# Filler products around a first norm, a norm split into token pairs, and a moved transpose of maxima

**Profile.** The page is one execution under the profiler, slowest core; times in us unless marked ns, Lnnn a source line. Parts: engine busy times, 40 slices in busy tenths (PEclk is TensorE's granted clock), DMA queues, the critical chain, the costliest instruction groups (busy, mean ns, idle before and its releaser), DMA issues.

```text
span 472.5 us, 7131 instructions; the slowest of 8 cores (465.0 to 472.5 us)
## 1 busy us (share of the span) xinstructions
PE 425.4 (90%) x2653; PEld 202.3 (43%) x2653; DVE 333.2 (71%) x663; ACT 269.7 (57%) x476; POOL 165.0 (35%) x187
## 2 busy tenths in 40 slices
PE   1699999999868999988888888899899999999996
PEld 1348746657334322221212122123355566556655
DVE  5854475845787889999999999966564954344435
ACT  2574255276354467888888888896536222322240
POOL 2997826993416100201012010165032322322240
PEclk9988888888888788999999999999999999999999
DMA  7992000000101124100000000000000000000002
GB/s 223 292 278 61 1 0 1 1 0 1 45 1 33 44 70 107 42 1 24 8 18 26 1 24 9 18 1 2 0 2 1 0 1 2 1 1 0 1 0 90
DMA packets 16597, 16.95 MB, mean 36 GB/s; under 512 B 2865, under 2 KB 15026, under 8 KB 16562
## 3 DMA queue, kind: packets, MB, share of 16 engines
q1 hardware_dynamic: 16418, 16.39, 12.4%
q10 hardware_dynamic: 144, 0.10, 0.1%
HBM read 12.16 MB, written 1.05 MB: 28 GB/s over the span
## 4 chain that ended last, share of the span: by engine, by line
PE 73%; ACT 11%; DVE 11%; issue 3%; POOL 1%; DMA 1%; SPq 0%; DVEq 0%; ACTq 0%; POOLq 0%
PE bank L1126 38%; PE bank L1410 12%; ACT r L1070 9%; PE bank L1398 9%; PE bank L1230 4%; PE bank L1140 2%; DVE r L1560 2%; DVE r L1681 2%; PE bank L1420 2%; PE bank L1309 1%; DVE row_max L1774 1%; DVE xT L1580 1%; DVE bn L1541 1%; DMA x_tok<-in_L_attn_x_dram 1%; PE bank L1184 1%
## 5 line engine op out<-in xcount | busy, mean ns | idle before, releaser
L1070 ACT ACTIVATE r<-bank 128x512 f32<-128x512 f32 x256 | 130.9, 602 | 19.0 <-PE bank L1398 18.9
L1774 DVE TENSOR_REDUCE row_max<-bank 128x1 f32<-128x512 f32 x224 | 136.1, 680 | 1.6 <-PE bank L1309 0.6
L1398 PE MATMUL bank<-q_stack,k_stack 64*128 64x512 f16 x256 | 74.8, 385 | 13.9 <-ACT r L1070 12.5
L1309 PE MATMUL bank<-k_stack,q_stack 64*128 64x512 f16 x256 | 78.8, 395 | 1.9 <-DVE row_max L1774 1.0
L1410 PE MATMUL bank<-r 128*32 128x512 f32 x512 | 68.8, 609 | 2.0 <-ACT r L1070 0.9
L882 POOL TENSOR_TENSOR r<-r 128x512 f16<-128x512 f32 x32 | 37.4, 1170 | 75.8 <-ACT r L1088 74.3
L1081 ACT ACTIVATE r<-bank 128x512 f32<-128x512 f32 x32 | 19.0, 597 | 76.0 <-PE bank L1126 76.0
L1398 PEld LDWEIGHTS bank<-q_stack,k_stack 64*128 64x128 f16 x256 | 18.0, 94 | 90.4 <-ACT r L1070 77.8
L1845 DVE TENSOR_TENSOR r<-r,bank 128x512 f32<-128x512 f32 x32 | 21.9, 685 | 46.4 <-PE bank L1126 45.1
L1126 PE MATMUL bank<-xT,wg_hi 128*128 128x512 f16 x128 | 43.3, 379 | 0.0
L1126 PE MATMUL bank<-xT,wu_hi 128*128 128x512 f16 x128 | 43.3, 379 | 0.0
(11 more groups left out here) (239 smaller groups left out, 731.2 us busy)
## 6 DMA issues: line engine op xcount, KB each, us to landing
k_stack<-in_L_ffn_Wg_dram SPq DMA_DIRECT2D x1, 2048.0 KB, 10.7
q_stack<-in_L_ffn_Wu_dram SPq DMA_DIRECT2D x1, 2048.0 KB, 19.9
q_stack<-r SPq DMA_DIRECT2D x18, 64.0 KB, 2.3
k_stack<-r SPq DMA_DIRECT2D x18, 64.0 KB, 2.3
x_tok<-in_L_attn_x_dram SPq DMA_DIRECT2D x4, 256.0 KB, 4.0
wd_hi<-in_L_attn_w_dram SPq DMA_DIRECT2D x1, 1024.0 KB, 9.9
wd_lo<-in_L_attn_w_dram SPq DMA_DIRECT2D x1, 1024.0 KB, 12.8
r<-in_L_ffn_Wd_dram SPq DMA_DIRECT2D x4, 256.0 KB, 2.8
```

The costliest lines, as they stand in the source:

```text
L1070: act.activation(probs[:, tile % P_SLOTS, :], col_bank((exp_done, tile + 1))[:], ACT.Exp, scale=SCALE).then_inc(exp_done, 1)
L1309: return pe.matmul(bank[row_bank[n]][:], qs[rows, g, hh % PH, it * P:(it + 1) * P], keys[rows, hh % PH], start=first, stop=last)
L1398: pe.matmul(col_bank((exp_done, tile + 1))[:], ks[rows, g, hh % PH, jt * P:(jt + 1) * P], qs[rows, g, hh % PH, ib * NB:(ib + 1) * NB], sta ...
L1774: dve.tensor_reduce(row_max[:, u % 2, it, hh, jb:jb + 1], bank[row_bank[n]][:], AX_X, ALU.max)\
```

**Old kernel.**

- time, median of 3 runs: 475.29 us
- the profiled execution's own time: 474.25 us
- span of its slowest core, core 5: 472.5 us
- spans of its 8 cores: 465.0 to 472.5 us
- mean granted TensorE clock, cores 4 and 5: 0.93
- mean granted TensorE clock, the other six: 0.98 to 0.99
- busy on core 5: TensorE, VectorE, ScalarE, GpSimd: 90%, 71%, 57%, 35%
- of the chain that ended last: TensorE, ScalarE, VectorE: 73%, 11%, 11%

**Computes.**

```python
x = x + linear_attention_and_ffn(_layernorm(x))   # 16 heads of 16, FFN of 1024
x = x + narrow_ffn(_layernorm(x))                 # 64 units, 16 inner units each
x = x + softmax_attention(_layernorm(x))          # latent keys and values of 64
x = x + eight_experts(_layernorm(x))              # 256 wide each

def narrow_ffn(x):
    s = jnp.einsum('btd,dm->btm', x, Win) + bin_
    h = jax.nn.relu(s[..., None] * W1 + b1)
    g = jnp.einsum('btmh,mh->btm', h, W2) + b2
    return jnp.einsum('btm,md->btd', g, Wout) + bout
```

**Modification.** Four things are edited. (1) Filler transposes of the identity stand ahead of the first transposes (16), between them and the second (22), and ahead of the first key and value products (2). (2) The second half of the narrow FFN's norm is taken by token pairs: aggregation, reciprocal root, application and transposes of tokens 4 and 5 come ahead of those of tokens 6 and 7; the first pair is applied ahead of `residual1(3)`. The fillers there go from 5 and 1 to 2 and 1 and write bank 5. The transposed tokens of this half go to banks 6 and 7. (3) The first two sums of the narrow FFN's second half stand ahead of the application of the next norm's first half. (4) The differences of tiles 36 and 37 stand ahead of the wait for the first maxima, with 2 fillers in place of 4 there, and 2 fillers ahead of tile 40 are dropped; ScalarE copies the maxima after the rectified differences of tiles 36 and 37.

```diff
-T_BANK = (4, 0, 0, 4, 0)
+T_BANKS = ((4, 5, 6, 7), (0, 1, 2, 3), (0, 1, 6, 7), (4, 5, 6, 7), (0, 1, 2, 3))
...
+BY_PAIRS = ((NORM_EXPAND, 1),)
+def rstd_count(norm, s, part=None):
+    last = (norm, s)
+    halves = [(n, i) for n in range(norm + 1) for i in range(IB) if (n, i) <= last]
+    count = sum(2 if half in BY_PAIRS else 1 for half in halves)
+    return count - 1 if last in BY_PAIRS and part == 0 else count
+def tokens_of(s, part=None):
+    if part is None:
+        return range(s * HT, (s + 1) * HT)
+    return range(s * HT + 2 * part, s * HT + 2 * part + 2)
...
# GpSimd
-            rstds(NORM_EXPAND, 1, 0)
+            for part in range(2):
+                rstds(NORM_EXPAND, 1, 0, part)
...
# ScalarE
             for n in sorted(DIFFERENCE):
-                if n == MAX_TILES + 4:
+                if n == MAX_TILES + 8:
                     maxima_to_rows(0)
                 excess_of(n)
...
# TensorE
+            def first_pair_transposes(norm, i):
+                n = T_OF_NORM[norm]
+                pe.wait_ge(norm_done, norm * TT + HT * i + 2)
+                for c in range(KC):
+                    for t in range(2):
+                        pe.transpose(bank[T_BANKS[n][KC * i + c]][:, t * P:(t + 1) * P],
+                                     n_tok[:, HT * i + t, c * P:(c + 1) * P], ident[:])
...
+            def keep_array_busy_early(products):
+                for _ in range(products):
+                    pe.transpose(bank[3][:, 0:P], ident[:], ident[:])
-            for i in range(IB):
-                transposes(NORM_IN, i)
+            keep_array_busy_early(16)
+            transposes(NORM_IN, 0)
+            keep_array_busy_early(22)
+            transposes(NORM_IN, 1)
+            keep_array_busy_early(2)
...
             expand_out(0)
-            keep_array_busy(5)
+            first_pair_transposes(NORM_EXPAND, 1)
+            keep_array_busy(2, 5)
             transposes(NORM_EXPAND, 1)
-            keep_array_busy(1)
+            keep_array_busy(1, 5)
             expand_in(1)
...
             for n in JOINED:
-                if n == MAX_TILES + 4:
-                    pe.wait_ge(excess_done, DIFFERENCES_AHEAD_OF_MAXIMA)
-                    keep_array_busy(4, OUT_BANK)
-                    maxima(0)
-                    keep_array_busy(1, OUT_BANK)
-                if n == MAX_TILES + 8:
-                    keep_array_busy(2, OUT_BANK)
                 for part in range(2):
                     for k in range(2):
                         difference(n + k, part)
+                if n == MAX_TILES + 4:
+                    pe.wait_ge(excess_done, DIFFERENCES_AHEAD_OF_MAXIMA)
+                    keep_array_busy(2, OUT_BANK)
+                    maxima(0)
+                    keep_array_busy(1, OUT_BANK)
                 for k in range(2, 4):
                     row_tile(n + k)
...
# VectorE
             sums(0, range(7, PAIRS))
+            norm_apply(NORM_EXPAND, 1, x_tok, n_tok, part=0)
             residual1(3)
-            norm_apply(NORM_EXPAND, 1, x_tok, n_tok)
+            norm_apply(NORM_EXPAND, 1, x_tok, n_tok, part=1)
             residual2(0)
             xT_los(T_EXPAND, 1)
             residual2(1)
+            sums(1, range(2))
             norm_apply(NORM_PROJECT, 0, x_tok, n_tok)
-            sums(1, range(4))
+            sums(1, range(2, 4))
```

More of the change, by code:

```diff
@@ L751, in x_centres, with rstds @@
                 pool.tensor_tensor(centre[:, half], zeros[:], scaled_mean[:, half], ALU.subtract).then_inc(centre_done, 1)
[L753 to L757, removed]
+            def rstds(norm, s, which_eps, part=None):
+                tokens = tokens_of(s, part)
+                at, n = slice(tokens[0], tokens[-1] + 1), len(tokens)
+                pool.wait_ge(stats_done, norm * TT + tokens[-1] + 1)
+                pool.tensor_tensor(var_eps[:, at], mv[:, at, 1], eps[:, which_eps, 0:n], ALU.add)\
                     .then_inc(eps_added, 1)
-                pool.wait_ge(eps_added, norm * 2 + s + 1)
-                pool.tensor_tensor(rstd[:, half], var_eps[:, half], neg_half[:], ALU.pow)\
+                pool.wait_ge(eps_added, rstd_count(norm, s, part))
+                pool.tensor_tensor(rstd[:, at], var_eps[:, at], neg_half[:, 0:n], ALU.pow)\
                     .then_inc(rstd_done, 1)
@@ L908, in xT_his @@
                         act.wait_ge(xT_full, 4 * n + k + 1)
-                        act.activation(xT[0][:, c, at], bank[T_BANK[n] + k][:], ACT.Copy).then_inc(xT_hi_done, 1)
+                        act.activation(xT[0][:, c, at], bank[T_BANKS[n][k]][:], ACT.Copy).then_inc(xT_hi_done, 1)
                     elif c:
@@ L913, in xT_his @@
                         for to in (xT[0][:, c, at], gtmp[n][:, k, :]):
-                            act.activation(to, bank[T_BANK[n] + k][:], ACT.Identity, bias=beta[:, c:c + 1],
+                            act.activation(to, bank[T_BANKS[n][k]][:], ACT.Identity, bias=beta[:, c:c + 1],
                                            scale=gamma[:, c:c + 1]).then_inc(last_affine, 1)
@@ L1138, in transposes @@
                 for c in range(KC):
-                    for t in range(HT):
-                        last = pe.transpose(bank[T_BANK[n] + KC * i + c][:, t * P:(t + 1) * P],
+                    for t in range(HT) if (norm, i) not in BY_PAIRS else (2, 3):
+                        last = pe.transpose(bank[T_BANKS[n][KC * i + c]][:, t * P:(t + 1) * P],
                                             (n_tok[:, HT * i + t] if normed is None else normed[:, t])
@@ L1149, in x_cols, with keep_array_busy @@
                 return lambda part, c: xT[part][:, c, lo:hi]
-            for i in range(IB):
-                transposes(NORM_IN, i)
+            def keep_array_busy(products, idle=7):
+                for _ in range(products):
+                    pe.matmul(bank[idle][:], ident16[:], wkv0[0][:, 0, :], start=True, stop=True)
+            def keep_array_busy_early(products):
+                for _ in range(products):
+                    pe.transpose(bank[3][:, 0:P], ident[:], ident[:])
[4 more added lines that the diff above has]
+            keep_array_busy_early(2)
             pe.wait_ge(split_kv.done, 1)
@@ L1325, in difference @@
                     row_product(n, ks_negated[g], False, True).then_inc(rows_full, 1)
-            def keep_array_busy(products, idle=7):
-                for _ in range(products):
-                    pe.matmul(bank[idle][:], ident16[:], wkv0[0][:, 0, :], start=True, stop=True)
             pe.wait_ge(attT0_done, 4)
@@ L1541, in norm_bn, with norm_aggr @@
                     dve.bn_stats(bn[:, t, :], src[:, t, :]).then_inc(bn_done, 1)
-            def norm_aggr(n, s):
-                dve.wait_ge(bn_done, n * TT + (s + 1) * HT)
+            def norm_aggr(n, s, part=None):
+                dve.wait_ge(bn_done, n * TT + tokens_of(s, part)[-1] + 1)
                 carry_wait()
-                for t in range(s * HT, (s + 1) * HT):
+                for t in tokens_of(s, part):
                     dve.bn_aggr(mv[:, t, :], bn[:, t, :]).then_inc(stats_done, 1)
@@ L1553, in norm_stats, with norm_apply @@
                 norm_aggr(n, s)
-            def norm_apply(n, s, src, dst, first=None):
-                dve.wait_ge(rstd_done, n * 2 + s + 1)
-                for t in range(s * HT, (s + 1) * HT):
+            def norm_apply(n, s, src, dst, first=None, part=None):
+                dve.wait_ge(rstd_done, rstd_count(n, s, part))
+                for t in tokens_of(s, part):
                     to = dst[:, t if first is None else t - s * HT, :]
@@ L1566, in xT_los @@
                     k = KC * i + c
-                    src = gtmp[n][:, k, :] if n in gtmp else bank[T_BANK[n] + k][:]
+                    src = gtmp[n][:, k, :] if n in gtmp else bank[T_BANKS[n][k]][:]
                     at = slice(i * NB, (i + 1) * NB)
@@ L1574, in xT_los @@
                         dve.wait_ge(xT_full, 4 * n + k + 1)
-                        dve.tensor_scalar(src, bank[T_BANK[n] + k][:], gamma[:, c:c + 1], beta[:, c:c + 1],
+                        dve.tensor_scalar(src, bank[T_BANKS[n][k]][:], gamma[:, c:c + 1], beta[:, c:c + 1],
                                           ALU.mult, ALU.add).then_inc(first_affine, 1)
@@ L1668, in residual1 @@
                 norm_bn(NORM_EXPAND, n, x_tok)
-                if n % 2:
-                    norm_aggr(NORM_EXPAND, n // 2)
+                if n >= 2:
+                    norm_aggr(NORM_EXPAND, 1, n - 2)
+                elif n == 1:
+                    norm_aggr(NORM_EXPAND, 0)
             def sums(i, pairs_of_units):
@@ L1858, in _ @@
                 dve.wait_ge(xT_full, k)
-                dve.tensor_copy(xT[0][:, c, 0:NB], bank[T_BANK[T_ROUTER] + c][:]).then_inc(xT_hi_done, 1)
+                dve.tensor_copy(xT[0][:, c, 0:NB], bank[T_BANKS[T_ROUTER][c]][:]).then_inc(xT_hi_done, 1)
             xT_los(T_ROUTER, 0)
```

**Predicted.** The prediction took a short serial chain of waits through all three places as the bound: 1.9 us (first norm), 0.9 (narrow FFN) and 1.1 (maxima) sum to 3.9, less half a microsecond, giving 471.9 us, range 469.7 to 475.0.

**After the run.** The edit saved 0.79% of the run time.

The kernel takes 471.74 us (median of 4 runs, 471.59 to 472.49) against 475.51 us before, 3.77 us less; the ratio is 0.9921, 95% interval 0.9906 to 0.9936. Some executions on this chip are disturbed (a die at a much lower clock); the ratios and the medians leave them out.

A forecast was written before the change was run, and what follows sets the result against it.

The forecast's parts named there:

- the narrow FFN's part: Narrow FFN: pairwise norm readies the first bank 0.3 us sooner, two sums use VectorE's 1.41 us wait; together 0.9 us.
- the half microsecond taken off for later waits: After the changed places: half a microsecond subtracted from the 3.9 us sum for what later waits absorb.
- The first norm: First norm: filled pauses speed second transposes (0.7 us) and about six products (1.3), 0.2 more, less 0.3 for fillers: 1.9 us.
- The 0.2 us hoped for in the first transposes: First norm: filled pauses would also save some 0.2 us in the first transposes.
- the way to slower: Fillers draw cores 4 and 5 to 0.81 some 10 us sooner; if the drop also lasts longer, about 476.5 us; slower: 0.08.
- Cores 4 and 5 as the slow cores: First products: the forecast named cores 4 and 5 for the clock drop to 0.81, products there running a fifth slower.
- The maxima: First maxima: differences go first, ScalarE starts the last pair about 1.1 us sooner; turned maxima come 0.4 us later, which fits.

**Why the prediction was right, and where it was not.**

The kernel became 3.77 us faster, 475.51 to 471.74, for two reasons, each shown by a run of its own: with the fillers around the first norm alone it took 473.85 us (an interval of 0.3 to 3.3 us less than before), and with the moved maxima alone 473.51 us (0.9 to 3.4 us less). The third part, the narrow FFN's, ran alone at 475.01 us, a ratio of 1.000. The forecast was 471.9 us; that its total came within 0.2 us is in part luck. Two misses cancel: the narrow FFN's part, counted at 0.9 us, gave 0.33 us on the median core and nothing on the slowest, and the half microsecond taken off for later waits was hardly needed.

**The first norm, forecast 1.9 us: right, but for one term.** The claim was that TensorE starts its first products at the lower of its two levels after an idle stretch. Without fillers it paused 5 us and its first six products came every 0.43 us; with them it paused 1 us and they came every 0.22. With the fillers the granted clock rises to 1.00 at 12.8 to 15.4 us, ahead of the second transposes; the second trace of the unchanged kernel has its first record of 1.00 at 20.0 to 22.7 us. The Trainium skill, page "TensorE: Matmul & The Clock Gate", Part 1, says that the array's default is 1.2 GHz and that activity releases it to 2.4 GHz; by that rule the trace agrees, with 0.43 and 0.22 us for the same product. From the start of the second transposes to the seventh product a core takes 2.44 us with the fillers and 4.32 us (median of the second trace of the unchanged kernel) without, 1.88 us less. The second transposes gave more than forecast, 0.88 us in place of 0.7, as the 1.27 us taken for them belongs to a granted clock of 0.81; at 1.00 they take 1.09. The 0.2 us hoped for in the first transposes never came (1.97 us against 1.94): on core 3 the 16 fillers end 4.35 us ahead of them, and in that pause the granted clock falls from 1.00 to 0.50. The first attention's output products end 2.04 us earlier on the median core, 1.51 us in the run with the fillers alone.

**The fillers' price, named as the way to slower: it came, smaller.** The forecast feared a granted clock of 0.81 some 10 us earlier. It came some 3 us earlier, at 24.1 to 25.7 us in place of 26.9 to 28.6 in the second trace of the unchanged kernel. At 0.26 us a product in place of 0.22 that is an estimated half microsecond. Not all of it is the fillers' doing: over three traces with them the fall lies between 22.5 and 26.2 us, over four without them between 23.8 and 28.9. The stretch does not last longer at its other end, which comes at 185.7 to 186.9 us, about 2 us sooner than before. With the fillers alone the clock fell at 22.6 to 23.1 us, which fits the smaller gain there. The 476.5 us named for this case is worked out from no row.

**Cores 4 and 5 as the slow cores: a misreading without consequence.** The forecast took these two for the cores whose clock falls. The profile before caught an execution in which the other six kept theirs. In a second trace of the same kernel all eight stand at 0.93, as in most executions. The Trainium skill, page "TensorE: Matmul & The Clock Gate", Part 1, describes a third state of 13/16 that a peak-current limit gives to a whole die. The level agrees (0.81); that it takes a whole die does not fit the first trace, where cores 6 and 7 read 1.00, apart from short falls to 0.50, while cores 4 and 5 read 0.81 from 27 to 188 us.

**The narrow FFN, forecast 0.9 us: this step failed.** The change took the norm of the narrow FFN's second half by token pairs, and moved the first two sums of that half ahead of the next norm's application. The forecast counted VectorE's 1.41 us wait for the reciprocal root as free room for the two sums. They do not fit: the first waits 1.01 us of it for the pair that ScalarE makes, and the application behind them starts 2.4 us after the statistics in place of 1.4. TensorE, which waits for it, pauses 2.31 us on most cores in place of 1.34. On cores whose clock holds, the stretch from the last hidden product to the second output products falls by 0.95 us all the same, from 36.54 to 35.59, as forecast. On cores whose clock falls to the lower level it gains much less or loses: up to 36.71 us in the trace after, and up to 37.22 us with this part alone. The time is that of the slowest of eight cores, and in none of the three traces of a kernel with the sums ahead did all eight escape. Putting the sums back gave 36.04 to 36.07 us on every core and, in one run, the same time, 471.55 us. So the token pairs are worth 0.5 us on each core, and the moved sums nothing that the time shows.

**The maxima, forecast 1.1 us: right.** With the products of two more difference tiles ahead of the turning of the first maxima, ScalarE no longer idles 1.67 us for the maxima. From the rectified pair ahead of them to the first column product every core takes 6.42 us, and 7.57 us in the second trace of the unchanged kernel: 1.15 us less. The maxima were to come 0.4 us later; counted from that pair they came 0.2 us later (2.94 us behind it, not 2.75), and their landing had not held the column products back. The whole stretch from the first row product falls by 1.3 us, but ahead of these rows it varies by 0.3 us between traces without this part. Alone, this part took 2.0 us off the time, 0.8 us more than the rows give. The interval of 0.9 to 3.4 us holds 1.15, so the rest may be noise. In the second trace of the unchanged kernel the clock of cores 2 and 5 fell once more behind that stretch, and their stretch to the end is 295.99 and 295.42 us where the other cores' is at most 295.16; no core shows that with the maxima moved. But it was also absent in the runs with only the other parts, so it stays open where the 0.8 us come from.

**Half a microsecond for later waits: hardly any.** On the median core the gain of the first norm is the same at the last query product (37.32 to 35.27 us) as at the output products. Only the two earliest cores lost some of it, as on core 5 after:

```profile
38.68 3.62 ACT L911 ACTIVATE wu_hi<-q_stack 128x4096 f16<-128x4096 f32 x1 [4.38 <-DMA q_stack<-in_L_ffn_Wu_dram]
...
39.56 5.33 PE L1226 MATMUL bank<-r 128*128 128x136 f32 x32 [0.39 <-DVE r L1655]
...
42.21 0.67 ACT L948 ACTIVATE r<-bank 128x272 f32<-128x272 f32 x2
```

There ScalarE's copies of the attention's sums stand in its queue behind the weight conversion, which waits for a load; TensorE's products, which need them, take 5.33 us where the same core took 4.75 in the first trace of before.

**What to carry to other kernels.**

Where a wait of one engine looks like free room, ask what stands behind the inserted work in that queue, which engine waits for it, and whether the inserted work has its own inputs by then; here 1.41 us of room on VectorE became 1 us more pause on TensorE, and on some cores a slower clock. Measure a change between the rows just ahead of it and just behind it: a wider stretch gave 1.3 us where the change gave 1.15. When the time is that of the slowest of eight cores, a gain that holds on three or four of them is no gain: read a stretch on every core, and prefer the order that gives the same time on all. Before a clock or a core is blamed on a change, take a second trace of the unchanged kernel.

**What the runs showed of the hardware that was not expected.**

Whether a core runs at a granted clock of 0.81 from about 25 to 188 us varies from execution to execution of the same kernel: six cores at full clock in one trace (spans 465 to 468 us), none in the other (472.2 to 473.3 us). Where it falls, neighbouring cores fall together: with the moved maxima alone cores 0 and 1 at 27.5 and 27.3 us, 2 and 3 at 23.9 and 24.1, 4 and 5 at 28.5 and 28.7, 6 and 7 at 25.1 and 24.9. Behind the same pause of TensorE of 2.31 us, with fillers ahead of it, the next eight transposes took up to 1.97 us on some cores and 1.27 on others in the same execution; with the sums put back they took 1.27 on all eight, behind pauses of at most 1.34 us. The clock also rose during transposes: around the first norm TensorE of core 3 had run nothing but the identity fillers and the norm's first eight transposes when its granted clock rose from 0.50 to 1.00 at 14.83 us, and the eight transposes behind the rise took 1.09 us where those ahead of it had taken 1.97.
